# Attention sweep with the chosen columns stationary and the values streaming

**Profiler page.** The page is one execution under the profiler, slowest core; times in us unless marked ns, Lnnn a source line. Parts: engine busy times, 40 slices in busy tenths (PEclk is TensorE's granted clock), DMA queues, the critical chain, the costliest instruction groups (busy, mean ns, idle before and its releaser), DMA issues. The chain is left out here.

```text
span 2857.4 us, 53402 instructions; the slowest of 8 cores (2833.8 to 2857.4 us)
## 1 busy us (share of the span) xinstructions
PE 2412.7 (84%) x21039; PEld 1277.2 (45%) x21039; DVE 2565.0 (90%) x3773; ACT 2219.6 (78%) x2950; POOL 323.6 (11%) x357
## 2 busy tenths in 40 slices
PE   3708998899889888898889989999468999987999
PEld 2503444344334444444434434444255666663465
DVE  5679999999999999999999999999578999987265
ACT  1139999999999999999999999999355666663111
POOL 0000000000000000000000000000035777760000
PEclk9759999999999999999999999999758999998987
DMA  6876666666566666666666666321310000008700
GB/s 196 265 231 187 200 200 198 184 200 201 174 209 200 191 192 201 194 196 189 203 191 193 197 194 200 100 62 44 97 49 1 1 1 1 1 1 281 248 4 4
DMA packets 196996, 420.20 MB, mean 147 GB/s; under 512 B 19957, under 2 KB 103925, under 8 KB 196490
## 3 DMA queue, kind: packets, MB, share of 16 engines
q1 hardware_dynamic: 183930, 403.32, 45.9%
q10 hardware_dynamic: 12816, 13.45, 1.5%
HBM read 403.46 MB, written 13.24 MB: 146 GB/s over the span
## 5 line engine op out<-in xcount | busy, mean ns | idle before, releaser
L664 ACT ACTIVATE att_side<-att_left,gat_right 128x1024 int8<-128x1024 f32 x1676 | 1747.8, 1145 | 13.6 <-DMA att_left<-left_t 11.9
L802 PE MATMUL att_ps_v<-att_sel,att_vals 128*64 128x512 fp8e4 x8192 | 1008.9, 390 | 240.7 <-DVE att_sel L767 231.1
L802 PEld LDWEIGHTS att_ps_v<-att_sel,att_vals 128*64 128x64 f16 x8192 | 473.8, 111 | 656.6 <-issue 369.2
L815 PE MATMUL att_ps_d<-att_sel,gat_wden 128*2 128x512 fp8e4 x8192 | 533.6, 381 | 17.6 <-DVE att_sel L767 17.6
L755 DVE TENSOR_TENSOR att_sel<-att_side,gat_mask 128x1024 uint32<-128x1024 uint32 x304 | 372.3, 1225 | 5.6 <-ACT att_side L664 2.5
L767 DVE TENSOR_TENSOR att_sel<-att_sel,gat_mask 128x1024 uint32<-128x1024 uint32 x304 | 372.4, 1225 | 0.0
L815 PEld LDWEIGHTS att_ps_d<-att_sel,gat_wden 128*2 128x2 f16 x8192 | 149.5, 81 | 361.7 <-issue 241.0
L738 DVE TENSOR_SCALAR att_side<-att_left,att_neg_right 128x1024 uint8<-128x1024 f32 x372 | 280.2, 753 | 6.5 <-DMA att_left<-left_t 6.5
L755 DVE TENSOR_TENSOR att_sel<-att_side,att_mask 128x1024 uint32<-128x1024 uint32 x208 | 254.5, 1224 | 0.4 <-issue 0.4
L767 DVE TENSOR_TENSOR att_sel<-att_sel,att_mask 128x1024 uint32<-128x1024 uint32 x208 | 254.7, 1224 | 0.0
L120 DVE TENSOR_SCALAR gat_mask<-gat_adjr 128x1024 uint8<-128x1024 f32 x304 | 210.6, 693 | 37.4 <-DMA gat_adjr<-in_adj_w_dram 35.9
(11 more groups left out here) (299 smaller groups left out, 2942.1 us busy)
## 6 DMA issues: line engine op xcount, KB each, us to landing
gat_adjr<-in_adj_w_dram SPq DMA_DIRECT2D x512, 512.0 KB, 4.0
att_vals<-values_d SPq DMA_DIRECT2D x512, 128.0 KB, 3.8
gnn_adjr<-in_adj_own_dram SPq DMA_DIRECT2D x16, 2048.0 KB, 16.0
att_left<-left_t SPq DMA_DIRECT2D x32, 512.0 KB, 5.0
values_d<-prep_parts ACTq DMA_DIRECT2D x16, 512.0 KB, 3.0
att_d<-att_att SPq DMA_DIRECT2D x8, 512.0 KB, 5.7
gnn_w<-in_w_t_dram SPq DMA_DIRECT2D x2, 1364.0 KB
gnn_w<-in_w_t_dram SPq DMA_DIRECT2D x2, 512.0 KB
```

The source lines that it names most:

```text
L664: op = nc.scalar.activation(side[:, step % SIDE_RING, j, :], left[:, run % 2, :], ACT.Sign, bias=right[:, t, h:h + 1])
L802: op = nc.tensor.matmul(ps_v[rows, run % 2, a, :], vals[:, step % VALUE_RING, j, g, :], streamed(step, g, j, a), start=(k == 0 and j == 0) ...
L815: op = nc.tensor.matmul(ps_d[row:row + 2, a, :], wden[:, k * ST + pair + odd, h, g, :], streamed(step, g, pair + odd, a), start=(k == 0 an ...
```

**Timings so far.**

| | before |
|---|---|
| median of 3 runs | 2845.67 us |
| profiled execution's own time: its span on the slowest core (core 2) | 2857.4 us |
| spans of the other cores in it | 2833.8 us and up |
| VectorE (DVE) busy over the span | 2565.0 us, 90% |
| TensorE (PE) busy | 2412.7 us, 84% |
| ScalarE (ACT) busy | 2219.6 us, 78% |
| weight loads (PEld) busy | 1277.2 us, 45% |
| granted TensorE clock, mean on core 2 | 0.931 |

**Reference program.**

```python
h = (x_tan @ W.T).reshape(n, H, D)                 # n = 8192, H = 4 heads, D = 32
e_l = jnp.einsum('nhd,hd->nh', h, a_l)
e_r = jnp.einsum('nhd,hd->nh', h, a_r)
logits = jax.nn.leaky_relu(e_l[:, None, :] + e_r[None, :, :], negative_slope=0.2)
mask = (adj + jnp.eye(n) > 0)[:, :, None]
attn = jax.nn.softmax(jnp.where(mask, logits, NEG_INF), axis=1)
out = jnp.einsum('ijh,jhd->ihd', attn, h).reshape(n, -1) + bias
```

**Modification.** A run is now a window and a pair of heads, with 32 steps of two tiles; a step still covers 4 x 128x1024 signs, and there are still 512 steps. VectorE makes one "and" over both heads with the mask broadcast, and no exclusive or: TensorE sums the values over the chosen columns (the lower branch for both sets of values, 2 x 66 columns for each head) and over the whole mask (the upper set of values of both heads, 2 x 66 columns), and the upper branch is the whole less what was chosen. The chosen columns (128 of them) and the mask columns are stationary, and 132 value columns stream past; each of the eight blocks of 128 rows i has a PSUM bank, which holds 396 sums. The values stay in SBUF and no longer go through DRAM; the sums come out with rows i on the partitions, so the fold is gone. ScalarE copies the eight banks after each run. VectorE computes one of a step's four sign tiles in each step, and two in 14 of 32 steps and in the last window. 33 masks, not 64, are made before the sweep, and the ring of masks holds 68.

```diff
-ST = 4
+ST = 2
+HP = 2
+PAIRS = H // HP
+MASKS_BEFORE = 33
+MASK_RING = MASKS_BEFORE + 35
...
+        vals = k.sb("vals", [P, NT, H, 2, 2, DV], FP16)
...
-            MASKS_AT_PROJECTION = 3
+            MASKS_AT_PROJECTION = 1
...
 def sides_on_vector(k, last_window):
-    return (ST - 1,) if last_window or k in VECTOR_STEPS else ()
-VECTOR_STEPS = (0, 2, 3, 5, 6, 8, 9, 11, 12, 13, 15)
+    both = last_window or k in BOTH_STEPS
+    return tuple(hh * ST + ST - 1 for hh in range(HP)) if both else ((HP - 1) * ST + ST - 1,)
+BOTH_STEPS = (1, 3, 5, 7, 10, 12, 14, 17, 19, 21, 23, 26, 28, 30)
+TAKE_AT = 2
+SUM_AT = (5, 6, 7, 8)
...
+    HC = 4 * DV
+    COLS = HP * HC + HP * 2 * DV
...
+        sums = s.sb("sums", [P, WT, COLS])
+        ps = s.ps("v", [P, WT, BLK])
...
             def _(act):
+                def take_sums(run):
+                    if run > 0:
+                        act.wait_ge(summed, run)
+                    if run >= PAIRS and run % PAIRS == 0:
+                        act.wait_ge(reduced, run // PAIRS)
+                    for t in range(WT):
+                        act.wait_ge(block_done, run * WT + t + 1)
+                        nc.scalar.activation(sums[:, t, :], ps[:, t, 0:COLS], ACT.Copy).then_inc(taken, 1)
...
+                def put_together(run, stage):
...
+                    below, above = by_head[:, :, :, 0, 0, :], whole[:, :, :, 0, :]
+                    if stage == 0:
+                        dve.wait_ge(taken, (run + 1) * WT)
+                        link(nc.vector.tensor_tensor(all_parts[:, :, :, 0, :], all_parts[:, :, :, 0, :],
+                                                     all_parts[:, :, :, 1, :], ALU.add))
+                    if stage == 1:
+                        link(nc.vector.tensor_tensor(above, above, by_head[:, :, :, 1, 0, :], ALU.subtract))
+                        link(nc.vector.tensor_tensor(above, above, rows[0], ALU.mult))
+                        link(nc.vector.tensor_tensor(below, below, rows[1], ALU.mult))
+                    if stage == 2:
+                        link(nc.vector.tensor_tensor(above, above, below, ALU.add))
+                        link(nc.vector.reciprocal(rec[:, :, :], above[:, :, :, D]))
...
-                    nc.vector.tensor_tensor(chosen[:, 1], side32[:, step % SIDE_RING], rows,
-                                            ALU.bitwise_and).then_inc(sel1_ready, 1)
+                    nc.vector.tensor_tensor(sel32[:, step % SEL_RING], side32[:, step % SIDE_RING],
+                                            rows.unsqueeze(1).to_broadcast([P, HP, ST * WB // 4]),
+                                            ALU.bitwise_and).then_inc(sel_ready, 1)
...
-                    nc.vector.tensor_tensor(chosen[:, 0], chosen[:, 1], rows, ALU.bitwise_xor).then_inc(sel0_ready, 1)
...
+                def below(pair, k, step, i, hh, b):
+                    nc.tensor.matmul(ps[:, b, hh * HC:(hh + 1) * HC],
+                                     sel[:, step % SEL_RING, hh, i, b * P:(b + 1) * P].bitcast(F8),
+                                     vals[:, k * ST + i, pair * HP + hh, :, :, :].rearrange("p g s d -> p (g s d)"),
+                                     start=(k == 0 and i == 0 and hh == 0), stop=(k * ST + i == NT - 1),
+                                     skip_group_check=True)
+                def masked(w, pair, k, i, b):
+                    t = k * ST + i
+                    return nc.tensor.matmul(ps[:, b, HP * HC:COLS].rearrange("p (h x) -> p h x", h=HP),
+                                            masks.place(mask, w * NT + t).squeeze(1)[:, b * P:(b + 1) * P].bitcast(F8),
+                                            vals[:, t, pair * HP:(pair + 1) * HP, 1, :, :].rearrange("p h s d -> p h (s d)"),
+                                            start=False, stop=(t == NT - 1), skip_group_check=True)
+                for run, w, pair, k, step in steps():
+                    pe.wait_ge(sel_ready, step + 1)
+                    if k == 0 or k == STEPS - 1:
+                        for b in range(WT):
+                            if k == 0 and run > 0:
+                                pe.wait_ge(taken, (run - 1) * WT + b + 1)
+                            for i in range(ST):
+                                for hh in range(HP):
+                                    below(pair, k, step, i, hh, b)
+                                op = masked(w, pair, k, i, b)
+                            if k == STEPS - 1:
+                                op.then_inc(block_done, 1)
+                    else:
+                        for i in range(ST):
+                            for hh in range(HP):
+                                for b in range(WT):
+                                    below(pair, k, step, i, hh, b)
+                            for b in range(WT):
+                                op = masked(w, pair, k, i, b)
```

More of the change, by code:

```diff
@@ L516 @@
+    return tuple(hh * ST + ST - 1 for hh in range(HP)) if both else ((HP - 1) * ST + ST - 1,)
+BOTH_STEPS = (1, 3, 5, 7, 10, 12, 14, 17, 19, 21, 23, 26, 28, 30)
 SIDE_RING = 3
 SEL_RING = 3
[L518 to L529, removed]
+TAKE_AT = 2
+SUM_AT = (5, 6, 7, 8)
+ROWS_AT = (9, 13, 18)
+TANH_AT, SQUARE_AT = 11, 16
@@ L602, in load_left @@
                     if run >= 2:
[L604 to L615, removed]
+                        sp.wait_ge(sel_ready, (run - 1) * STEPS)
+                    pair, w = run % PAIRS, run // PAIRS
+                    rows = left_t[pair * HP:(pair + 1) * HP, w * WB:(w + 1) * WB]
+                    sp.dma_start(left[:, run % 2, :, :], rows.partition_broadcast(P)).then_inc(left_in[run % 2], 16)
                 def store_rows(w):
@@ L623, in _ @@
                 load_left(0)
-                load_values(0)
-                for run, w, h, k, step in steps():
+                for run, w, pair, k, step in steps():
                     if k == 0 and run + 1 < RUNS:
                         load_left(run + 1)
-                    T = NT + step + ADJ_RING - 1
+                    T = MASKS_BEFORE + step + ADJ_RING - 1
                     if T < masks.total:
                         masks.load(sp, T)
-                    if step + 1 < TOTAL:
-                        load_values(step + 1)
-                    if w > 0 and h == 1 and k == STEPS - 1:
+                    if w > 0 and pair == 0 and k == STEPS - 1:
                         store_rows(w - 1)
@@ L655, in _ @@
-                for run, w, h, k, step in steps():
+                    nc.scalar.activation(tanh, att[:, :, :], ACT.Square, scale=0.5).then_inc(squared, 1)
+                for run, w, pair, k, step in steps():
                     if step >= SIDE_RING:
-                        act.wait_ge(sel1_ready, step - SIDE_RING + 1)
+                        act.wait_ge(sel_ready, step - SIDE_RING + 1)
                     if k == 0:
                         act.wait_ge(left_in[run % 2], 16 * (run // 2 + 1))
-                    for j in range(ST):
+                    for j in range(HP * ST):
@@ L662, in _ @@
                         if j not in sides_on_vector(k, w == NW - 1):
-                            t = k * ST + j
-                            op = nc.scalar.activation(side[:, step % SIDE_RING, j, :], left[:, run % 2, :], ACT.Sign,
-                                                      bias=right[:, t, h:h + 1])
+                            hh, t = j // ST, k * ST + j % ST
+                            h = pair * HP + hh
+                            op = nc.scalar.activation(side[:, step % SIDE_RING, hh, j % ST, :], left[:, run % 2, hh, :],
+                                                      ACT.Sign, bias=right[:, t, h:h + 1])
@@ L666, in _ @@
                     op.then_inc(side_act, 1)
-                    if run > 0 and k == 2:
-                        copy_values(run - 1)
-                    if w > 0 and h == 1 and k == ROWS_AT + 3:
+                    if run > 0 and k == TAKE_AT:
+                        take_sums(run - 1)
+                    if w > 0 and pair == 0 and k == TANH_AT:
                         take_tanh(w - 1)
-                    if w > 0 and h == 1 and k == ROWS_AT + 6:
+                    if w > 0 and pair == 0 and k == SQUARE_AT:
@@ new lines, in put_together @@
+                def put_together(run, stage):
+                    w, pair = run // PAIRS, run % PAIRS
+                    link = Chain(dve, chain_dve, run * OPS + (0, 1, 4, 6)[stage])
+                    heads = slice(pair * HP, (pair + 1) * HP)
+                    rows = [scale01[:, w * WT:(w + 1) * WT, g, heads].unsqueeze(3).to_broadcast([P, WT, HP, DV])
+                            for g in range(2)]
+                    below, above = by_head[:, :, :, 0, 0, :], whole[:, :, :, 0, :]
[10 more added lines that the diff above has]
+                        link(nc.vector.reciprocal(rec[:, :, :], above[:, :, :, D]))
+                    if stage == 3:
+                        if pair == 0 and w > 0:
```

(84 more changed lines are left out.)

220 lines of the change are left out of this document (58 added, 162 removed).

**Effect.** The edit saved 7.6% of the run time.

| | before | changed |
|---|---|---|
| median of the runs | 2855.62 us (4 runs) | 2640.98 us (4 runs, 2624.85 to 2667.04) |
| ratio | | 0.9244, 95% interval 0.9169 to 0.932 |
| span of the profiled execution | 2857.4 us | 2622.8 us |
| preparation, to the first instruction of the sweep on VectorE | 202 us | 158 us |
| sweep, to the first instruction of the next part on GpSimd | 1843 us | 1650 us |

The ratio is that of the fast runs and leaves out the slowest run of each kernel; in the changed kernel's (2667.04 us) the cores of one die took longer at a lower granted clock. The medians differ by 215 us. The spans of the two profiled executions differ by 235 us, 43 in the preparation and 193 in the sweep, with 2 us lost behind it: the profiled execution of the changed kernel was the fastest of its four.

What follows compares the result with a forecast made beforehand. The prediction took VectorE to bound the sweep, with TensorE deciding after the change: 448 x 3.2 + 64 x 2.95 = 1622, with the ends 1640 us. The sweep loses 200 us, the preparation some 10: 2640 us, between 2560 and 2770.

Steps and rivals of the forecast that it cites:

- TensorE's price: Sweep, TensorE: 48 pairs of a 128-column load and a 132-column matmul at 62 to 63 ns, 3.0 us a step.
- 0.48 ns a column: Sweep, TensorE: rate from two 512-column matmuls side by side in 246 ns, so 132 columns need 63 ns.
- one-byte and two-byte data take half the time of f32: Sweep, TensorE: f32 pairs of 128 and 128 columns take 124 ns each, so the new pairs take 62 ns.
- the engine that decides: Sweep: TensorE decides, needing 3.0 us a step, about what VectorE needs at 3.1 us.
- VectorE's load: Sweep, VectorE: 1810 - 627 + 301 + 21 + 40 + 50 = 1595 us, 3.1 us a step.
- Putting the sums together: Sweep, VectorE: doing this on larger operands adds an estimated 40 us.
- The "and" that follows its own comparison directly: Sweep, VectorE: its wait now shows, about 0.1 us a step, 50 us.
- the last window makes no masks: Last of eight windows of the sweep: 64 steps at 2.95 us, against 3.2 us in the other seven.
- The ends: Start and end of the sweep: put at 18 us, taking it from 1622 to 1640 us.
- some 10 us: Preparation before the sweep: it loses this much with 31 masks fewer.
- The rival: Sweep, TensorE: load not hidden, 80 ns a pair, step 3.84 us, kernel 2965 us; slower by over 1%: 0.11.

**Why the prediction was right.**

The prediction was 2640 us, with 2560 to 2770 us as range, and the changed kernel took 2640.98 us against 2855.62 us. The direction and the main causes held: VectorE bounds the sweep, and TensorE can afford the three sums. But several terms were off and cancelled, so the closeness of the number is luck in part. In the two profiled executions the sweep gained 193 us where 200 were forecast, and the preparation 43 where some 10 were; together that is 26 us more than was forecast. The medians, 215 us apart, show little of it: the profiled execution of the changed kernel was its fastest, and the forecast started from a median of 2846 us before, where the four runs give 2856.

**The main cause.** VectorE set the pace of the attention sweep, with ScalarE just behind it, and the change relieved both at once: it drops one of two bitwise operations of 1.23 us in each of 512 steps, and gives VectorE 400 of ScalarE's signs. The sweep went from 1843 to 1650 us, 193 of the 235 us between the two profiled spans. Removing the operation isn't enough by itself: with that alone taken out of the kernel before, ScalarE, busy for 1791 of 1817 us, held the kernel at 2817 us, a gain of 44 us. (Moving the signs alone wasn't run; VectorE, busy for 1812 of the 1843 us, had no room for them.) With both done in the kernel before, and its old order of the matmuls kept, it took 2652 us, but that kernel left out one of the three sums of values that "whole mask less lower branch" needs. With the third sum in, the old order took 3260 us, with TensorE busy for 50.0 of 50 us in the stretch from 300 to 350 us. So VectorE's and ScalarE's relief is where the time came from, and the new order of the matmuls (chosen columns stationary, values streaming) is what makes it affordable.

**TensorE's price.** The prediction put a pair of a 128-column load and a 132-column matmul at 62 to 63 ns, from f32 pairs at 124 ns and from 0.48 ns a column in wide matmuls. Measured: 57.5 ns; 48 pairs are 2.8 us, not 3.0, under a step of 3.15 us. The 0.48 ns was a mean of busy time over the whole sweep; at full clock, with the old order of matmuls and TensorE the engine that sets the pace, two 512-column matmuls side by side started every 0.215 us, 0.42 ns a column. That one-byte and two-byte data take half the time of f32 was assumed, and no run here tests it; the 62 ns that it gave came within 5 ns. The forecast also called TensorE the engine that decides. It decides whether the change can pay at all, as the 3260 us show, but it doesn't set the pace: VectorE waited 0.2 us directly for it in the whole sweep, and with a third of the pairs taken away the changed kernel stayed at 2636 us. The two are close, though: in the last run of 32 steps, which makes no masks, TensorE is busy for 77.5 of 80 us and VectorE for 78.9, and behind VectorE's last chosen columns TensorE had 7 us of matmuls left, which VectorE sat out (7.9 us). The Trainium skill, "TensorE: Matmul & The Clock Gate", section "Back-to-back issue gap", gives a sustained spacing of about 81 ns for load and matmul pairs of 128 columns; by that figure 48 pairs would take an estimated 3.9 us, more than the 3.59 us of a step before, and the kernel would be slower. This trace doesn't agree, at 57.5 ns, and the measurement decides.

**VectorE's load.** It was forecast at 1595 us in the sweep, and VectorE was busy for 1554 us. Two terms of that sum were estimates. Putting the sums together was to add 40 us; its operations took 96 us before and 89 us after, so it added nothing. The "and" that follows its own comparison directly was to cost about 0.1 us a step; from the start of the comparison to the start of the next operation it is 0.78 us, where it was 0.67, so some 56 us in all, which fits. What the forecast left out are waits for data: the adjacency tiles of the masks came late once in each run, 51 us in the sweep. The load of the left terms had become one of 1024 KB, ahead of the tiles on the same queue; split into two of 512 KB, eight steps apart, it let the waits for tiles before the masks fall from 48.6 to 10.5 us and took the kernel to 2579 us, 0.9053 (0.9028 to 0.9077) of the kernel before where the changed one has 0.9244 (0.9169 to 0.932). So the 47 us too much for the sums and the 51 us of waits that were missing nearly cancelled. ScalarE was forecast at 1411 us and measured 1415. The sweep was forecast at 1640 us and took 1650. The Trainium skill, "DMA: Bandwidth & Descriptors", section "Queues, rings and completion order", says that each DMA engine takes the descriptors of a ring in their order; the waits behind the large load, and their end when it was split, agree with that.

**Steps that missed.** First, "the last window makes no masks": with 33 masks made beforehand, masks are still made in the first 31 of its 64 steps. It took 202 us (1584 to 1786), not 64 x 2.95 = 189, while the seven windows before it took 1412 us, not 1434. The ends, put at 18 us, took 36: 14 before the first chosen columns, while the left terms were loaded, and 22 behind the last step. Second, the preparation was to lose "some 10 us". It lost 43 us (202 to 158). Each of the 31 masks that left it cost the wait for its tile as well, and not just 0.6 us of VectorE: VectorE's waits for tiles in the preparation fell from 35.2 us to 2.0. With 14 masks fewer in the kernel before and nothing else changed, the sweep began 21 us earlier and these waits fell to 15.2 us. At 1.5 us each, 31 masks make 46 us. By the mean over the eight cores 14 masks fewer brought 24 us and 31 fewer 45, so the later ones bring somewhat less.

**The rival.** The strongest way to a slower kernel was a load that doesn't hide behind so short a matmul, 80 ns a pair and 2965 us. In the changed kernel the loads are spaced 57.5 ns apart, with the matmuls running beside them, so it hides.

**What stays open.** The changed sweep began 43 us earlier, where the masks' price gives 46; the start differs by 6 us between the cores of the kernel before, so these can't be told apart. Whether the end of the stores of values to DRAM has a part in the 43 wasn't tested; the kernel before with 14 masks fewer kept those stores and accounts for the size without them. Nor was it followed why the waits for tiles grew from 48.6 to 67.0 us when a third of TensorE's pairs was taken away.

**What to carry to other kernels.**

Before pricing the removal of an operation, write down the busy time of every engine in that stage: here removing 627 us from VectorE alone gained 44 us, because ScalarE stood 20 us behind, and the rest of the gain came only when work was moved as well. When algebra saves one engine an operation and costs TensorE a further sum, price that sum in both orders of the operands: here, of the two orders that were run, all three sums fitted only with the values streaming, 132 columns at 57.5 ns with their load hidden. And when transfers are merged into larger ones, look at what queues behind them: one of 1024 KB in each run of 100 us cost some 39 us, 1.5% of the kernel.

**What the runs showed of the hardware.**

A load of 128 fp8 columns hides fully behind a matmul of 132 fp16 columns at the granted clock of 1.0: 57.5 ns a pair, 0.44 ns a column, nearly as dense as matmuls of 512 columns, two side by side (0.42 ns a column, at the same clock). f32 pairs of 128 and 128 columns took 124 ns at the same clock. After TensorE had waited 5.85 us for VectorE, sixteen such loads took 1.67 us, not 0.96, at a granted clock of 0.50, the lower of the two levels (1.2 GHz):

```profile
1292.78 1.67 PEld L740 LDWEIGHTS att_ps_v<-gat_vals,att_sel 128*128 128x128 fp8e4 x16 [6.03 <-DVE att_sel L721]
1292.78 1.94 PE L740 MATMUL att_ps_v<-gat_vals,att_sel 128*128 128x132 f16 x16 [5.85 <-DVE att_sel L721]
```

```profile
1292.00:1296.00 4.00, 3.22 (x30) 3.22 (x31) 3.97 (x6) 3.24 (x4) 0.00 (x0) 0.50 0.65 217
```

The first two lines are from the changed kernel's timeline, the last is its busy time in the stretch from 1292 to 1296 us (the clock stands before the DMA share).

And an operation put onto the engine that sets the pace can cost less than its length where that engine also has waits: the exclusive or put back into each step of the changed kernel takes 1.14 us from start to start, and the sweep grew by 0.95 us for each.
